# Routing each half of the tokens by itself in a two-layer kernel with 64 experts

**Profile.** The page is one execution under the profiler, slowest core; times in us unless marked ns, Lnnn a source line. Parts: engine busy times, 40 slices in busy tenths (PEclk is TensorE's granted clock), DMA queues, the critical chain, the costliest instruction groups (busy, mean ns, idle before and its releaser), DMA issues.

```text
span 488.4 us, 8916 instructions
## 1 busy us (share of the span) xinstructions
PE 405.5 (83%) x1971; PEld 287.4 (59%) x1975; DVE 274.9 (56%) x667; ACT 142.8 (29%) x290; POOL 208.1 (43%) x216
## 2 busy tenths in 40 slices
PE   1999985999896899699948999999999999995000
PEld 1544332433674746347837888899889888883000
DVE  5999999999993799812101333333334323330395
ACT  1860020111001491411202443444344333432010
POOL 8999910003612007777700425342534343424021
PEclk9999998899999899899978999999999999999555
DMA  7999997000301002322231898899789957911791
GB/s 273 353 343 342 384 365 202 0 0 1 117 0 59 1 0 87 110 95 91 78 103 46 264 272 261 297 291 304 231 253 311 309 190 245 294 37 48 245 292 64
DMA packets 51548, 88.65 MB, mean 182 GB/s; under 512 B 6604, under 2 KB 30916, under 8 KB 51520
## 3 DMA queue, kind: packets, MB, share of 16 engines
q1 hardware_dynamic: 45520, 76.78, 49.5%
q0 software_dynamic: 5856, 11.54, 6.9%
q10 hardware_dynamic: 144, 0.01, 0.0%
HBM read 56.75 MB, written 35.73 MB: 189 GB/s over the span
## 4 chain that ended last, share of the span: by engine, by line
PE 55%; DVE 21%; POOL 9%; issue 8%; DMA 4%; POOLq 1%; ACT 1%; SPq 1%; ACTq 0%; DVEq 0%
PE ps L849 19%; POOL slots L486 8%; DVE W L941 8%; PE ps L867 8%; PE ps L868 7%; PE ps L716 5%; PE ps L683 4%; PE ps L704 4%; PE ps L762 4%; DVE R L940 2%; DMA R<-parts 2%; PE ps L724 1%; PE ps L668 1%; DVE R L1180 1%; DVE A L1182 1%
## 5 line engine op out<-in xcount | busy, mean ns | idle before, releaser
L500 POOL DMA_INDIRECT parts<-H,target x79 | 76.1, 963 | 128.2 <-ACT H L648 83.1
L849 PE MATMUL ps<-A,ring 128*112 128x128 f32 (+3 forms) x768 | 102.0, 290 | 2.4 <-issue 2.3
L849 PEld LDWEIGHTS ps<-A,ring 128*112 128x112 f32 (+1 forms) x768 | 97.4, 184 | 9.2 <-issue 8.0
L1152 DVE TENSOR_TENSOR H<-ps,L 64x128 f32<-64x128 f32 (+1 forms) x64 | 19.8, 309 | 120.2 <-ACT L L637 119.9
L486 POOL DMA_INDIRECT slots<-R,addr_u x48 | 48.2, 1004 | 39.9 <-issue 39.9
L464 POOL TENSOR_SCALAR R<-ident_b,lut_p 128x128 bf16<-128x128 bf16 x48 | 55.6, 1176 | 0.1
L941 DVE SCALAR_TENSOR_TENSOR W<-R,lut,W 128x1024 f32<-128x1024 bf16 (+1 forms) x45 | 53.6, 1191 | 0.0
L648 ACT ACTIVATE H<-ps,weight 128x256 f32<-128x256 f32 (+1 forms) x79 | 35.6, 470 | 54.8 <-PE ps L868 52.0
L704 PE MATMUL ps<-xT,W 128*128 128x512 f32 (+1 forms) x96 | 44.6, 621 | 8.4 <-DVE H L909 6.8
L867 PE MATMUL ps<-ring,L 112*128 112x256 f32 (+1 forms) x158 | 48.5, 388 | 0.2 <-DVE L L1155 0.2
L868 PE MATMUL ps<-ring,H 128*128 128x256 f32 (+1 forms) x158 | 47.1, 379 | 0.0
(11 more groups left out here) (151 smaller groups left out, 522.9 us busy)
## 6 DMA issues: line engine op xcount, KB each, us to landing
ring<-in_wgu SPq DMA_DIRECT2D x32, 704.0 KB, 4.6
slots<-zeros SPq DMA_DIRECT2D x1, 12384.0 KB, 46.8
A<-slots SPq DMA_DIRECT2D x64, 129.0 KB, 3.1
ring<-in_wda SPq DMA_DIRECT2D x32, 224.0 KB, 4.8
parts<-zeros SPq DMA_DIRECT2D x1, 6144.0 KB, 59.6
R<-parts SPq DMA_DIRECT2D x8, 768.0 KB, 10.0
ring<-in_wdc SPq DMA_DIRECT2D x32, 128.0 KB, 5.1
parts<-H,target POOLq DMA_INDIRECT x79, 5.0
```

Source lines behind the costliest of these rows:

```text
L500: pool.indirect_dma_start(out=parts_d, in_=ye[0:m, u, e, j], out_offset=bass.IndirectOffsetOnAxis(ap=target[0:m, u, e, j:j + 1], axis=0), ...
L849: mm = pe.matmul(out, rgu[u][:, e, c, lo:lo + m], xeT[:, b, e, c, 0:n], start=c == 0, stop=c == DC - 1)
```

**Timings so far.**

| what | value |
|---|---|
| time, median of 3 runs | 491.83 us |
| profiled execution: time, span | 490.21 us, 488.4 us |
| TensorE matmul busy | 405.5 us (83%) |
| VectorE busy | 274.9 us (56%) |
| ScalarE busy | 142.8 us (29%) |
| GpSimd busy | 208.1 us (43%) |
| mean granted TensorE clock | 0.936 |
| chain that ended last, TensorE | 55% of the span |
| chain that ended last, the 48 list writes (L486) | 8% of the span |
| VectorE's writes of the last gating (L997) | start at 154.79 us |
| bank copy and rows copy of one "qk" job by ScalarE (L588, L601) | 0.58 and 1.26 us |
| load of a ScalarE table (L577, L584) | 1.28 us |
| last part of `address` (L1062 to L1070), first half | 176.07 to 181.40 us |
| distance between starts of two list writes | 1.28 us |

**Computes.**

```python
xn = _layernorm(x)                      # no scale, no shift
s = attention(xn)                       # q, k, v; softmax over features; Wo
scores = softmax(xn @ gate_w.T)         # (1024, 64)
topk_w, topk_idx = top_k(scores, 6)
topk_w = topk_w / (topk_w.sum(-1, keepdims=True) + 1e-20)
# the place of a token in its expert's list is the number of tokens ahead of it
# that chose the same expert; lists hold at most C = 2 * (6 * 1024 / 64) = 192
buf[expert, place] = xn[token]
eo = (silu(buf @ w_gate.T) * (buf @ w_up.T)) @ w_down.T
y[token] += eo[expert, place] * topk_w
x = x + s * silu(y + shared_swiglu(xn))
```

**Modification.** The work behind the second layer's first layernorm is done by halves. The statistics, the root, the transposes, the logits and the choice of the first half no longer wait for the second half's gating. The first half's root is placed on ScalarE between the third and the fourth silu of layer 0, and TensorE transposes the first half ahead of the second half's output projection. JOBS is ordered by halves, too: four "qk" and two "v" jobs of the first half use two banks only; the second half's transposes and logits stand behind them. ScalarE copies both parts of the second half's xT. The mask `chosen` comes from `match_replace`, which strikes the six best scores, and no longer from a sum over the one-hot tensor; the one-hot tensor is made later (`locate`). The transposes of the first pair of experts stand behind the last job instead of ahead of it. SyncE reads the first pair's size before it waits for the list writes.

```diff
+        JOBS = ([(kind, i) for hf in range(NH) for kind, i in [("qk", hf * TH + t) for t in range(TH)]
+                 + [("v", c * NH + hf) for c in range(DC)]] + [("score", b) for b in range(B)]
                 + [("vmix", b) for b in range(B)] + [("mixed", b) for b in range(B)] + [("shared", b) for b in range(B)])
-        POSITIONS_BEFORE = {("qk", 5): 0, ("score", 0): 1}
+        EARLY = TH + DC
+        POSITIONS_BEFORE = {("qk", TH): 0, ("score", 0): 1}
+        ROOT_BEFORE = ("v", 0)
+        def bank_of(j):
+            return j % 2 if j < EARLY else j % 4
...
             sp.wait_ge(s_sizes, 1)
+            first_full = full_of(sp, 0)
             sp.wait_ge(s_scat, 16 * SCAT)
             for b in range(UNROLL):
-                load_slots(b, b, full_of(sp, b))
+                load_slots(b, b, first_full if b == 0 else full_of(sp, b))
...
+            def root(hf):
+                ts = slice(hf * TH, (hf + 1) * TH)
+                act.wait_ge(s_stat, hf + 2)
+                act.activation(rstd[:, ts], rstd[:, ts], ACT.Sqrt).then_inc(s_root, 1)
+
             for i in range(NT // 2):
+                if stage and i == NT // 2 - 1:
+                    root(0)
                 act.wait_ge(s_d, i + 1)
                 act.activation(gate0[:, 2 * i:2 * i + 2].rearrange("p t d -> p (t d)"), ps[:, 4 + i],
                                ACT.Silu).then_inc(s_g, 1)
...
-            act.wait_ge(s_stat, 2)
-            act.activation(rstd[:], rstd[:], ACT.Sqrt).then_inc(s_root, 1)
-            for hf in range(NH):
+            def take_xT1(hf):
                 act.wait_ge(s_tr, NT + TH * (hf + 1))
-                act.copy(xT[:, 1, half[hf]], ps[:, 2 + hf]).then_inc(s_xTb, 1)
-            for hf in range(NH):
+                act.copy(xT[:, 1, half[hf]], ps[:, 2 * hf + 1]).then_inc(s_xTb, 1)
+                if hf == 1:
+                    act.copy(xT[:, 0, half[hf]], ps[:, 2 * hf]).then_inc(s_xTa, 1)
...
+            take_xT1(0)
+            exponents(0)
...
             for j, (kind, n) in enumerate(JOBS):
+                if (kind, n) == ROOT_BEFORE:
+                    root(1)
+                if j == EARLY:
+                    take_xT1(1)
+                    exponents(1)
...
                 elif kind in ("mixed", "shared"):
-                    if (kind, n) == JOBS[-1]:
-                        act.wait_ge(s_sizes, 1)
-                        take_slots(0, 1, full_of(act, 0)[0])
...
+            act.wait_ge(s_sizes, 1)
+            take_slots(0, 1, full_of(act, 0)[0])
...
+                if stage and hf == 1:
+                    transposes(lambda t: rows[:, t, 0], s_xn1, range(TH))
                 pe.wait_ge(s_att, DC * (hf + 1))
                 for t in tiles:
...
+            logits(0)
...
             for j, (kind, n) in enumerate(JOBS):
-                bank = ps[:, j % 4]
+                bank = ps[:, bank_of(j)]
                 if (kind, n) in POSITIONS_BEFORE:
                     positions(POSITIONS_BEFORE[kind, n])
-                if (kind, n) == JOBS[-1]:
-
-                    pe.wait_ge(s_fa, sum(kind not in BY_DVE for kind, _ in JOBS[:-2]))
-                    pe.wait_ge(s_sizes, 1)
-                    pe.wait_ge(s_xz, 1)
-                    full = full_of(pe, 0)
-                    for e in range(2):
-                        transpose_slots(0, e, 1, full[e])
+                if j == EARLY:
+                    transposes(lambda t: rows[:, t, 0], s_xn1, range(TH, NT))
+                    logits(1)
...
                 elif kind == "score":
                     if n == 0:
-                        pe.wait_ge(s_fa, NT)
+                        pe.wait_ge(s_fa, NT + DC * NH)
...
+            pe.wait_ge(s_fa, sum(kind not in BY_DVE for kind, _ in JOBS[:-2]))
+            pe.wait_ge(s_sizes, 1)
+            pe.wait_ge(s_xz, 1)
+            full = full_of(pe, 0)
+            for e in range(2):
+                transpose_slots(0, e, 1, full[e])
             pe.wait_ge(s_fa, sum(kind not in BY_DVE for kind, _ in JOBS))
...
+            for c in range(DC):
+                quotient(0, c)
+            quotient(1, 0)
+            gated(0)
+            gated(1)
+            quotient(1, 1)
...
+            moments(x1_ready, tiles_of[0])
+            normalise(2, tiles_of[0], row_of, s_xn1)
+            take_xT(1, 0)
...
+                link(dve.tensor_copy(best[:, ts, 0:TOPK], top[:, ts, 0:TOPK]))
+                for t in tiles_of[hf]:
+                    ins = dve.match_replace(struck[:, t], best[:, t], scores[:, t], STRUCK)
+                link(ins)
+                dve.tensor_scalar(chosen[:, ts], struck[:, ts], STRUCK, None, ALU.is_equal).then_inc(s_mask, 1)
+
+            def locate(hf):
...
-                with nc.allow_low_precision(reason="0 or 1"):
-                    dve.tensor_reduce(chosen[:, ts], onehot[:, ts].rearrange("p t k e -> p t e k"), AX.X,
-                                      ALU.add).then_inc(s_mask, 1)
...
-            for hf in range(NH):
-                subtract_peak(hf)
-            for hf in range(NH):
-                choose(hf)
-                fill_rows(hf)
-                address(hf)
+            link(dve.memset(best[:, :, TOPK:], -1.0))
+            gated(2)
+            gated(3)
+            subtract_peak(0)
+            choose(0)
+            moments(x1_ready, tiles_of[1])
+            locate(0)
+            fill_rows(0)
+            normalise(3, tiles_of[1], row_of, s_xn1)
+            address(0)
+            subtract_peak(1)
+            choose(1)
+            locate(1)
+            fill_rows(1)
+            address(1)
```

More of the change, by code:

```diff
@@ L59 @@
 FAR = 65536.0
+STRUCK = -2.0
 def fsize(t):
@@ L108, in program @@
         chosen = A[:, 5120:5376].bitcast(BF16).rearrange("p (t e) -> p t e", t=NT)
+        struck = A[:, 6912:7424].rearrange("p (t e) -> p t e", t=NT)
         onehot = A[:, 5376:6912].bitcast(BF16).rearrange("p (t k e) -> p t k e", t=NT, k=TOPK)
@@ L159, in program @@
         top = sb("top", [P, NT, 8])
+        best = sb("best", [P, NT, 8])
         top_i = sb("top_i", [P, NT, 8], U32)
@@ L286, in program @@
         TH = NT // NH
-        JOBS = ([("qk", t) for t in range(NT)] + [("v", i) for i in range(DC * NH)] + [("score", b) for b in range(B)]
+        JOBS = ([(kind, i) for hf in range(NH) for kind, i in [("qk", hf * TH + t) for t in range(TH)]
+                 + [("v", c * NH + hf) for c in range(DC)]] + [("score", b) for b in range(B)]
                 + [("vmix", b) for b in range(B)] + [("mixed", b) for b in range(B)] + [("shared", b) for b in range(B)])
         BY_DVE = ("vmix",)
-        POSITIONS_BEFORE = {("qk", 5): 0, ("score", 0): 1}
+        EARLY = TH + DC
[3 more added lines that the diff above has]
+            return j % 2 if j < EARLY else j % 4
         def bank_free(eng, j):
-            if j >= 4:
-                by_dve = JOBS[j - 4][0] in BY_DVE
-                n = sum((kind in BY_DVE) == by_dve for kind, _ in JOBS[:j - 3])
+            earlier = [i for i in range(j) if bank_of(i) == bank_of(j)]
+            if earlier:
+                by_dve = JOBS[earlier[-1]][0] in BY_DVE
+                n = sum((kind in BY_DVE) == by_dve for kind, _ in JOBS[:earlier[-1] + 1])
                 eng.wait_ge(s_fd if by_dve else s_fa, n)
@@ L575, in _, with exponents @@
                 return
-            act.wait_ge(s_stat, 2)
-            act.activation(rstd[:], rstd[:], ACT.Sqrt).then_inc(s_root, 1)
-            for hf in range(NH):
+            def take_xT1(hf):
                 act.wait_ge(s_tr, NT + TH * (hf + 1))
-                act.copy(xT[:, 1, half[hf]], ps[:, 2 + hf]).then_inc(s_xTb, 1)
-            for hf in range(NH):
+                act.copy(xT[:, 1, half[hf]], ps[:, 2 * hf + 1]).then_inc(s_xTb, 1)
+                if hf == 1:
+                    act.copy(xT[:, 0, half[hf]], ps[:, 2 * hf]).then_inc(s_xTa, 1)
+            def exponents(hf):
                 act.wait_ge(s_sub, hf + 1)
@@ L584, in _ @@
                 act.activation(v, v, ACT.Exp).then_inc(s_exp, 1)
+            take_xT1(0)
+            exponents(0)
             def take(j, out):
                 act.wait_ge(s_job, j + 1)
-                act.copy(out, ps[:, j % 4]).then_inc(s_fa, 1)
+                act.copy(out, ps[:, bank_of(j)]).then_inc(s_fa, 1)
             def take_slots(b, n, full):
@@ L607, in _ @@
                     for c in range(DC):
-                        ins = act.activation(attn[:, n, c], ps[:, j % 4, c * S:(c + 1) * S], ACT.Exp,
+                        ins = act.activation(attn[:, n, c], ps[:, bank_of(j), c * S:(c + 1) * S], ACT.Exp,
                                              bias=amax[:, n, c:c + 1], scale=HEAD1 ** -0.5, accum_out=asum[:, n, c:c + 1])
@@ L663, in _, with transposes @@
         def _(pe):
-            def transposes(xn, ready):
-                for t in range(NT):
+            def transposes(xn, ready, tiles):
+                for t in tiles:
                     pe.wait_ge(ready, t + 1)
```

(64 more changed lines are left out.)

**Estimate beforehand.** The list writes, then the last shared job, were taken to hold up the experts' loop. Writes 5.5 us, size half a microsecond, job about 5 us, list cost 1 us, clock gain 1 us: 11 us, so 481 us, range 478 to 485.5 us.

**Effect.** Faster: a run takes 3.1% less time than it did.

The changed kernel takes 476.75 us (median of 4 runs, 475.81 to 477.70) beside 491.66 us before (median of 4, 490.74 to 495.84), ratio 0.969, 95% interval 0.965 to 0.974. That is 14.9 us less. The profiled executions are closer together: 490.21 us before and 477.70 us after, spans of 488.4 and 475.9 us.

A forecast was written before the change was run, and what follows sets the result against it.

The forecast's parts named there:

- main mechanism: Ahead of the experts' loop: list writes start earlier and the last shared job leaves the path; sum 11 us.
- the first term: Start of the list writes: first half's statistics skip the last gating; first write near 177 us, 5.5 us earlier.
- SyncE's early reading of the first pair's size: Between the list writes and the slots: SyncE has read the size already, which saves half a microsecond.
- The second term: Last shared job ahead of the transposes: it and its copy leave the path, about 5 us; may cost 1 us.
- The clock: TensorE ahead of the transposes: its 6.16 us idle time shrinks, and slow products behind it may give back 1 us.

**Why the prediction was too high, though its main mechanism was right.**

The forecast was 481 us (478 to 485.5 us): a gain of 11 us by an earlier start of the list writes and by taking the last shared job off the way to the experts' loop. 476.75 us was measured, a gain of 14.9 us. Two terms of the sum were each about 1.5 us too small: the start of the writes, whose wait was misjudged, and the last job, from which 1 us was taken for nothing.

**The main cause, as forecast.** The loop over the experts starts when the 48 list writes have landed, and the routing by halves starts them earlier: 7.06 us, counted from layer 0's last down products. With three additions by GpSimd put between addresses and first write, the write came 3.4 us late and the first gate product 4.3 us, and the time rose by 4.3 us by the ratios and 5.2 us by the medians (481.93 us). With the first pair's transposes put back ahead of the last job, so that only the routing by halves, its new mask and SyncE's early reading of the size acted, the kernel took 478.81 us: 12.1 us less than the 490.92 us of the kernel before in the same rounds. With only the transposes moved behind the last job it took 485.48 us, 5.4 us less. The first part is the larger by far.

**The step that failed: the wait in the first term, and with it its size.** The prediction put the first write 5.5 us earlier, near 177 us; it came at 176.05 us, which is 7.06 us earlier when counted from layer 0, because layer 0 ran 0.66 us later in the execution after. The prediction had TensorE's counting of places (near 169 us) and the second half's root, behind a table load on ScalarE, hold VectorE up. Neither did, the root by a hair. The following rows of the timeline after show the root's table load, the root, VectorE's normalising that uses it, and the first address instruction:

```profile
166.62 1.28 ACT L586 ACT_TABLE_LOAD   x1
...
167.92 0.20 ACT L586 ACTIVATE rstd<-rstd 128x4 f32<-128x4 f32 x1
167.96 0.18 DVE L1109 COPY R<-token 128x24 f32<-128x24 f32 x1
...
168.16 0.18 DVE L932 RECIPROCAL rstd<-rstd 128x4 f32<-128x4 f32 x1
...
168.37 1.38 DVE L934 TENSOR_SCALAR R<-x_sb,mv,rstd 128x256 f32<-128x256 f32 x4
...
169.67 0.42 DVE L1119 TENSOR_SCALAR A<-ps 128x256 f32<-128x256 f32 x1
```

The root is done at 168.12 us, when VectorE is just finishing its piece before it (`fill_rows`, 168.14 us), and the counting (168.09 to 168.53 us) 1.1 us before the addresses start. VectorE works in one row from the logits to the addresses, with one wait of 0.48 us for ScalarE's exponentials. When the counting stood two jobs earlier, the first write came 36.09 us after layer 0's last down products, the same as in the changed kernel. When the mask was made by the old reduction, it came 1.34 us later, though the mask was still early enough. So the striking is worth its 1.34 us because it shortens VectorE's row of work. The rest of the 7.06 us, 5.7 us, is put down to the halves by subtraction; no run has the new mask without the halves.

**SyncE's early reading of the first pair's size: 0.5 us forecast, about 0.9 us found.** From the start of the last write to SyncE's first load went 3.45 us before and 2.58 us after. It was 3.45 us as well with only the transposes moved, and 2.58 us with the transposes put back, so it goes with the early reading. No run has that part alone.

**The second term that was too small, the last job: about 5 us less 1 us forecast, 5.55 us found.** From the first transposes to the first gate product went 7.66 us before and 2.11 us after. The 1 us was set aside for TensorE's list ending too late; it ended 1.5 us before the slots came. Counted from layer 0, the list ended 5.7 us earlier than in the kernel where only the transposes were moved (102.19 us and 107.87 us), where the prediction had about 4 us.

**The sum.** The forecast was 5.5 + 0.5 + 5 - 1 + 1 = 11 us. Counted in the two traces from layer 0's last down products, the start of the writes gives 7.06 us, a slightly shorter chain of writes 0.21 us, the early reading 0.87 us and the last job 5.55 us, less 0.10 us between the first load and the transposes: 13.59 us at the first gate product. The stretch behind it gives nothing and costs 0.43 us, so 13.16 us are left at the end of the span, 2.2 us above the forecast, and 12.5 us with the 0.66 us of layer 0.

**The clock: 1 us forecast, not found in the profiled pair.** The next fence is the view by stretches of the kernel before: us, busy time of each engine, and behind POOL the granted clock.

```profile
244.90:251.00 6.10, 0.00 (x0) 0.00 (x0) 0.00 (x0) 0.58 (x1) 0.05 (x1) 0.79 0.24 72
251.00:253.00 2.00, 1.97 (x8) 1.88 (x9) 0.39 (x1) 0.37 (x1) 0.00 (x0) 0.50 0.62 163
258.60:264.00 5.40, 5.30 (x27) 5.27 (x28) 0.83 (x3) 0.87 (x2) 0.00 (x0) 0.68 0.17 48
```

TensorE idled 6.1 us and then ran at 0.50, the 1.2 GHz level. The same view of the changed kernel:

```profile
242.15:243.60 1.45, 0.00 (x0) 0.00 (x0) 0.00 (x0) 0.59 (x1) 0.00 (x0) 1.00 0.30 69
243.60:245.00 1.40, 0.91 (x6) 0.62 (x6) 0.40 (x1) 0.37 (x1) 0.00 (x0) 1.00 0.64 178
245.70:251.00 5.30, 5.24 (x26) 5.19 (x27) 0.72 (x3) 0.88 (x2) 0.00 (x0) 0.68 0.42 108
```

The transposes kept the full clock (0.91 us against 1.54 us), but the gate products fell to 0.68 and took 5.19 us, as slow as before (5.15 us). Idle time alone does not tell when the clock falls: with the transposes put back, TensorE idled 2.98 us ahead of them and 2.14 us behind the job, more than in the changed kernel, and its clock stayed full:

```profile
240.30:243.20 2.90, 0.00 (x0) 0.00 (x0) 0.00 (x0) 0.59 (x1) 0.00 (x0) 1.00 0.54 125
243.20:246.80 3.60, 3.51 (x18) 2.79 (x18) 0.91 (x7) 0.37 (x1) 0.00 (x0) 1.00 0.51 127
248.90:252.40 3.50, 3.48 (x26) 3.47 (x27) 0.64 (x3) 0.88 (x2) 0.00 (x0) 1.00 0.44 112
```

There the first gate products took 3.52 us, and from the first to the last product of the loop went 186.0 us. It was 186.0 us as well with the counting earlier and 185.9 us with the old mask, both with 3.52 us for the first gate products. Where the clock fell it was 187.4 us before, 187.7 us after, 187.5 us with the writes delayed and 188.6 us with only the transposes moved. So the clock at the start of the loop is worth 1.4 to 2.6 us in these traces. What differs besides the idle times is the work between them: 3.51 us of products with the transposes put back, 0.91 us in the changed kernel. Which of the two decides was not tried. The Trainium skill, page "TensorE: Matmul & The Clock Gate", section "What's actually happening", has the two levels of the clock and says that the point at which it changes varies with where in a free-running count of the chip the work falls. No run here tests that count: the two idle times of the kernel with the transposes put back and of the changed one were traced once each.

**Why the traces show less than the medians.** The median gain is 14.9 us, the gain between the profiled executions 12.5 us. Of the 2.4 us between them, 1.45 us lie with the kernel before, whose traced execution took 490.21 us beside a median of 491.66 us, and 0.95 us with the changed kernel (477.70 us beside 476.75 us). Layer 0, which the change does not touch at that place, can be 0.66 us of the latter: its last down products started between 138.82 and 139.96 us in the seven traces, latest in the execution after. Nothing shows that the faster timed runs kept the full clock at the start of the loop: 1.00 in place of 0.68 over 5.3 us would raise the mean clock of the span by 0.0036, an estimate from these figures, but the three runs had means of 0.943 to 0.945, and the traced one 0.945. What made the kernel before faster in its trace stays open.

**The two paths now end together.** TensorE's list ended 1.5 us before the slots came. In the trace with the counting earlier, TensorE's clock was 0.86 from 196 to 218 us (0.94 in the changed kernel), the list ended last, and the transposes came 1.56 us later, counted from layer 0. With the old mask they came 4.2 us later, while the first write was only 1.34 us late. A further gain needs both paths shorter.

**What to carry to other kernels.**

Where a serial chain of small writes gates a long loop, whatever starts the first write earlier is worth its full time, as long as no other path ends later; look for the statistic or the choice that waits for tiles it does not need. Work that the gated loop does not need should stand in front of the gate and not behind it, and its price is to be read together with the clock after the idle time: two such fixes overlap, here 5.4 us and 12.1 us alone but 14.9 us together. A chain through several engines is sized by following the engine that hardly waits, here VectorE. When two paths end within 1.5 us of each other, a small change elsewhere can make the other one the bound.

**What the runs showed of the hardware.**

- A root between two silus costs ScalarE two table loads of 1.28 us, one ahead of it (146.38 us) and one behind it (149.09 us). The second half's root, between two copies, had its load start at 166.62 us, 0.02 us after the copy had ended, and itself started at 167.92 us, 0.02 us after the load had ended. The Trainium skill, page "ScalarE: Activation LUTs", section "What ACT_TABLE_LOAD costs", gives 1283 ns for the load and about 1380 ns more for a drain at each switch. The load agrees; the drain does not show here, and the measurement decides.
- One strike on 128x64 scores is a value load of 0.08 us and a replacement of 0.21 us; four tiles, 0.87 us. With the copy of 0.18 us and the comparison of 0.29 us this does what the reduction did in 2.88 us.
- TensorE kept the full clock over idle times of 2.98 and 2.14 us in one kernel and lost it after 1.51 and 1.20 us in another; between the two idle times stood 3.51 us of products in the first and 0.91 us in the second. A gain that rests on the clock at one place is to be taken from several executions.
